# Eight split tiles of sixteen in the second CIN layer, and full tiles in pairs

### What does this kernel compute?

```python
def _cin(x, Ws, bs):                       # x: batch x 32 fields x 32
    h = x
    for i, (W, b) in enumerate(zip(Ws, bs)):     # 128, 128 and 1 outputs
        O = W.shape[0]; H = h.shape[1]
        z = jnp.einsum('bhd,bmd,ohm->bod', h, x, W.reshape(O, H, F))
        z = jax.nn.relu(z + b[None, :, None])
        if i < n_layers - 1:
            half = O // 2
            h, direct = (z[:, :half, :], z[:, half:, :])
        else:
            direct = z
        directs.append(direct)
    return jnp.sum(jnp.concatenate(directs, axis=1), axis=-1)
...
h = jnp.maximum(h @ W_top1 + b_top1, 0.0)
h = jnp.maximum(h @ W_top2 + b_top2, 0.0)
y = h @ W_top3
```

### What was edited?

The list of layer 1's units is replaced. Before, tiles 1, 4, 8, 9, 11, 14 and 15 are split, five full tiles stand alone and four in two pairs (14 units). After, tiles 2, 4, 5, 8, 9, 12, 14 and 15 are split, two full tiles (3 and 13) stand alone and six in three pairs (13 units). `order` still puts layer 0 behind the first eight units; these held tiles 0 to 8 and now hold tiles 0 to 9. One more weight tile is split at the start. The places at which ScalarE and VectorE do a step's other work are counted in units, and now fall on other tiles.

```diff
-L1_UNITS = ((0, 1, PLAIN), (1, 1, CUT), (2, 1, PLAIN), (3, 1, PLAIN),
-            (4, 1, CUT), (5, 1, PLAIN), (6, 2, PLAIN),
-            (8, 1, CUT), (9, 1, CUT), (10, 1, PLAIN), (11, 1, CUT),
-            (12, 2, PLAIN), (14, 1, CUT), (15, 1, CUT))
+L1_UNITS = ((0, 2, PLAIN), (2, 1, CUT), (3, 1, PLAIN),
+            (4, 1, CUT), (5, 1, CUT), (6, 2, PLAIN),
+            (8, 1, CUT), (9, 1, CUT), (10, 2, PLAIN),
+            (12, 1, CUT), (13, 1, PLAIN), (14, 1, CUT), (15, 1, CUT))
```

### What did one profiled run look like?

How to read it: one execution, slowest core, us unless ns; L and a number is a source line. 1 busy time by engine, 2 the same in 40 slices (tenths; PEclk the granted TensorE clock), 3 DMA queues, 4 the chain that set the end, 5 groups by cost and what they waited for, 6 DMA issues and landing times.

```text
span 333.6 us, 3384 instructions; the slowest of 8 cores (323.1 to 333.6 us)
## 1 busy us (share of the span) xinstructions
PE 308.1 (92%) x912; PEld 170.4 (51%) x912; DVE 271.4 (81%) x240; ACT 191.0 (57%) x692; POOL 89.3 (27%) x69
## 2 busy tenths in 40 slices
PE   2753999769999999999999999999999999999997
PEld 1341444235645564556555555565556555655575
DVE  1307396398899999999899989998999899988950
ACT  1111231026587748784778477847774786579623
POOL 4774884038206800681058000000000000000000
PEclk9995999769999999999999999999999999999999
DMA  6576369965994389528951895089506900500000
GB/s 160 164 159 154 75 194 203 208 178 129 228 208 134 75 226 215 141 61 206 225 156 42 228 215 159 6 237 213 170 6 207 228 24 1 189 0 0 3 0 0
DMA packets 18694, 45.27 MB, mean 136 GB/s; under 512 B 4001, under 2 KB 10034, under 8 KB 16626
## 3 DMA queue, kind: packets, MB, share of 16 engines
q1 hardware_dynamic: 15474, 41.48, 48.3%
q0 software_dynamic: 2048, 1.05, 3.3%
q10 hardware_dynamic: 1152, 2.52, 2.5%
HBM read 29.31 MB, written 3.15 MB: 97 GB/s over the span
## 4 chain that ended last, share of the span: by engine, by line
PE 74%; DMA 8%; issue 5%; POOL 4%; SPq 4%; DVE 2%; ACT 2%; DVEq 0%; ACTq 0%
PE Z_odd L690 26%; PE Z_even L690 26%; PE Z L690 14%; POOL gath L378 4%; DMA xs<-fields_scratch 4%; DMA gath<-table,rows_sb 2%; PE G L702 2%; SPq L324 2%; PE S L710 1%; PE Z L670 1%; ACT r L464 1%; PE Z_odd L743 1%; DMA ids_sb<-ids 1%; PE Z L716 1%; PE Z_even L716 1%
## 5 line engine op out<-in xcount | busy, mean ns | idle before, releaser
L378 POOL DMA_INDIRECT gath<-table,rows_sb x64 | 88.8, 1388 | 91.0 <-DMA fields_scratch<-gath 70.5
L416 ACT ACTIVATE high<-raw 128x1024 fp32r<-128x1024 f32 (+1 forms) x64 | 63.4, 1001 | 82.9 <-DVE raw L581 73.0
L581 DVE TENSOR_TENSOR plain<-xs,hs 128x1024 f32<-128x1024 f32 (+1 forms) x56 | 85.3, 1523 | 0.1
L589 DVE TENSOR_TENSOR low<-raw,high 128x1024 fp32r<-128x1024 f32 x56 | 68.4, 1222 | 5.9 <-ACT high L416 5.9
L690 PE MATMUL Z<-plain,w_sb 128*128 128x512 f32 x128 | 64.0, 648 | 8.7 <-DVE plain L581 8.7
L581 DVE TENSOR_TENSOR raw<-xs,hs 128x1024 f32<-128x1024 f32 x56 | 67.5, 1218 | 0.2
L690 PE MATMUL Z_odd<-plain,w_sb 128*128 128x512 f32 x144 | 66.1, 595 | 0.0
L690 PE MATMUL Z_even<-plain,w_sb 128*128 128x512 f32 x144 | 65.8, 594 | 0.0
L453 ACT ACTIVATE direct<-direct 128x32 f32<-128x32 f32 x224 | 47.7, 214 | 0.2
L690 PEld LDWEIGHTS Z<-plain,w_sb 128*128 128x128 f32 x128 | 26.7, 209 | 38.0 <-issue 36.1
L581 DVE TENSOR_TENSOR plain<-xs,y 128x2048 f32<-128x2048 f32 (+1 forms) x18 | 36.6, 2047 | 7.3 <-DMA xs<-fields_scratch 4.1
(11 more groups left out here) (72 smaller groups left out, 214.5 us busy)
## 6 DMA issues: line engine op xcount, KB each, us to landing
xs<-fields_scratch SPq DMA_DIRECT2D x30, 512.0 KB, 9.3
hs<-hs SPq DMA_DIRECT2D x24, 448.0 KB
xf<-fields_scratch SPq DMA_DIRECT2D x16, 256.0 KB
y<-fields_scratch SPq DMA_DIRECT2D x28, 128.0 KB
fields_scratch<-gath SPq DMA_DIRECT2D x24, 128.0 KB, 6.1
w_sb<-w ACTq DMA_DIRECT2D x1, 1024.0 KB
gath<-table,rows_sb POOLq DMA_INDIRECT x64
xq<-fields_scratch SPq DMA_DIRECT2D x8, 128.0 KB
```

Source lines behind the costliest of these rows:

```text
L378: nc.gpsimd.indirect_dma_start(gath[:, slot, g * D:(g + 1) * D], None, table, bass.IndirectOffsetOnAxis(rows_sb[:, at:at + 1], 0)).then_in ...
L416: nc.scalar.activation(to, src, ACT.Copy).then_inc(high_done, 1)
L581: nc.vector.tensor_tensor(to, in0, in1, ALU.mult).then_inc(done[KIND[q]], 1)
L589: nc.vector.tensor_tensor(low[:, place, 0:n, :], raw[:, of, 0:n, :], high[:, place, 0:n, :].bitcast(f32), ALU.subtract).then_inc(low_done, 1)
```

### What were the times without the change?

| what | value |
|---|---|
| time, median of 3 runs | 337.06 us (335.11 to 337.17) |
| span of the profiled execution, slowest core (core 1) | 333.6 us |
| spans of the 8 cores | 323.1 to 333.6 us |
| busy: PE / DVE / ACT / POOL | 308.1 / 271.4 / 191.0 / 89.3 us |
| share of the chain that ended last: PE / DMA / DVE / ACT | 74% / 8% / 2% / 2% |
| DVE's waits for ACT's high part (L589), in all | 5.9 us in 9 |
| DVE's waits ahead of layer 2's product (L602) | 8.3 us in 8 |
| layer 2's six matmuls, one step's time on PE (start to next start) | 0.9 and 0.5 us |
| layer 0's share of a step | 4 full tiles and one folded pair of fp32r matmuls |

### What was expected?

The prediction took VectorE to become the limit in place of TensorE: seven steps 2.8 us longer in all, about 1 us lost in the first step and 0.3 given back in the last, together about +3, 340.0 us, range 335.0 to 344.5.

### Faster or slower?

Change in run time: +4.6%.

The changed kernel takes 349.64 us (median of 4, 348.7 to 351.29) beside 336.59 us before (median of 4, 335.11 to 337.17): ratio 1.0458, 95% interval 1.0406 to 1.0511. It is slower by 13 us.

The account below looks back on a forecast made before the run.

Parts of the forecast that it names:

- TensorE relieved by 0.34 us a step: On TensorE, splitting one more full tile takes 0.34 us off a step of about 34.0 us, 2.7 us over eight steps.
- VectorE's work of 32.7 + 1.07 = 33.8 us a step: VectorE's 32.7 us busy a step before, plus 1.07 us for the products and low part that replace three lone products.
- the third term of that sum: VectorE's wait for ScalarE's high parts, taken as 0.7 us a step and added to 32.7 + 1.07 us.
- the 34.5 us of the sum: VectorE's step, 32.7 + 1.07 + 0.7 us, more than TensorE's 33.7, so VectorE becomes the limit.
- the wait may grow: After layer 0, VectorE has fewer units up to split tile 14 while ScalarE writes hs and direct; no size given.
- 34.4 for 34.0 us a step: Seven steps counted at 34.4 us in place of 34.0, 2.8 us in all, and nothing gained in them.
- The claim behind the sum: VectorE's extra 1.07 us a step uses up its spare time, so it becomes the limit at 34.5 us.
- The loss of about 1 us in the first step: VectorE has no lead yet; the double at the step's head and split tile 9 behind it cost about 1 us.
- the 0.3 us given back in the last: The last step, with no layer 0 beside it, gives back about 0.3 us.
- The other side: VectorE's lead, refilled in each layer 0, covers its longer layer 1; TensorE stays the limit, 2.7 us off, 334.4 us.

### Why was the prediction wrong?

The main cause of the loss is where the new list puts split tiles against ScalarE's work, and not how many there are. A split tile goes from VectorE (raw product) to ScalarE (high part) and back to VectorE (low part). With the new list VectorE stands idle in each step 1.71 us for tile 14's high part and 0.99 us for tile 8's, and with 33.8 us of its own work that makes 36.49 us a step for 34.13, 14 us in six steps. With the same instructions and only these two low parts taken one unit later on VectorE, the step fell to 33.99 us and the time to 331.3 us, about 18 us below the changed kernel and about 3 us below the kernel before, which took 334.4 us beside it.

- The forecast was 340.0 us, slower by 3, with 335.0 to 344.5 as its range; 349.64 us was measured. The direction was right, the size was not, and the time lies outside the range.
- TensorE relieved by 0.34 us a step (a split tile takes it 1.38 us, a full one 1.72): the spacings are the same after, and its busy time fell by 1.5 us in all. It was not the limit after, so this brought nothing.
- VectorE's work of 32.7 + 1.07 = 33.8 us a step: it measured 33.79. Right, to the tenth.
- The failed step is the third term of that sum, VectorE's wait for ScalarE, carried over from before at 0.7 us a step. It measured 2.70 us, and these 2.0 us are the whole difference between the 34.5 us of the sum and the step of 36.49 us. Even for the kernel before, 0.7 was an average with the first and last steps in it: a steady step had 0.47 us. The prediction said that the wait may grow, for the right reason as to tile 14 (fewer units on VectorE between layer 0 and tile 14, while ScalarE writes `hs` and `direct`, layer 0's two halves), and gave it no price: it counted 34.4 for 34.0 us a step, where 36.49 for 34.13 was measured. One part of the reason was off: it had ScalarE wait for layer 0's last matmul, but in the changed kernel `hs` starts straight behind ScalarE's own sums of `direct`. The second wait, at tile 8, it did not see: the first eight units now end in two split tiles, so a raw product of 1.13 us stands where a double of 2.2 us stood between tile 8's product and its low part.
- The signs of both waits stood in the trace before, their sizes only roughly. From tile 11's raw product to tile 14's low part VectorE had 5.7 us of work and still waited 0.47, so a stretch of 4.7 us would have been priced at about 1.5 us, near the measured 1.71. That it comes so near is partly luck: ScalarE's row there lost an idle 0.48 us and gained four sums of 0.85 us. And tile 8's high copy ended at 201.98 us, 0.03 us ahead of the low part that needed it. With 8.2 us of VectorE's work cut to 6.0 and the old row of ScalarE, the price would have been 2.1 us; 0.99 was measured, since the new places also took four sums out of that row (8.14 us before, 7.0 after).
- The claim behind the sum, that the eighth split tile makes VectorE the limit and so costs time, does not hold. With eight split tiles in the old places the ratio to before was 1.0028 (0.9984 to 1.0072). With seven split tiles in the new places the kernel took 349.05 us, as slow as with eight. The 1.14 us that the eighth split tile adds on VectorE went into the 1.46 us a step that it had stood idle before (0.99 ahead of layer 2's product and 0.47 for tile 14), so it was nearly free.
- The loss of about 1 us in the first step, and the 0.3 us given back in the last: neither shows. The second step's first tile starts on TensorE at 86.44 us in place of 87.20, so in these two traces the first step lost nothing. VectorE idled there for a transfer of x anyway, 4.07 us before and 4.88 us after. From the eighth step's first tile to the end it is 41.7 us for 41.6.
- The other side, TensorE staying the limit and 2.7 us gained: once the two low parts were out of the way, TensorE was the limit again and the time 3 us below the kernel before. But a steady step gained 0.14 us and not 0.34, so only 0.8 of these 3 us lie in the six steady steps, and the nearness of the totals is partly luck.

The pairs themselves bring little. What follows a double product starts 2.21 us behind it, what follows two lone ones 2 x 1.14 us behind the first: 0.07 us saved for each pair. The Trainium skill, "Perfetto Trace Analysis", section "Optimizing Scalar/DVE Operations", puts the data-access overhead of a VectorE instruction on SBUF at about 60 ns and advises larger operations where the engine is saturated; the trace agrees with the figure. It also shows the price that the saving had here, since the list that made the pairs also changed which work stands between a product and its low part. The same section says that breaking up instructions may help where ScalarE is not saturated but causes bubbles on other engines. That is the case here, with ScalarE busy 57% of the span; what was tried was reordering, which took away all of the two waits, and no run here shows what breaking up would do.

### What carries over to other kernels?

Where two in-order engines hand tiles back and forth, add up for each handover the first engine's other work until it needs the answer, and the second engine's queue ahead of that answer; where the queue is the longer, the difference is the wait, whatever the busy shares say. A list that only regroups work moves these handovers, and a wait of the old trace is no estimate for the new one: take the durations from the trace, and count both the cover and the queue anew for the new list, as here pieces of ScalarE's queue moved too. A handover that is on time by 0.03 us before the change is the first to look at.

### What was not expected of the hardware?

The waits were steadier than I had thought such queues to be: 1.70 or 1.71 us in nearly every step on ScalarE's high part in three different kernels, and VectorE's 33.79 us of work, read from the changed kernel, together with the waits gave the steps of two other kernels within 0.1 us (36.34 for 36.42 with ScalarE's layer 2 pieces later, 35.34 for 35.35 with layer 0's direct half later). VectorE's instructions of 1.22 us start 1.14 us apart when they stand back to back, so the sum of their durations is 7% more than the time they take. By durations its step before is 14 raw and low parts, 5 lone and 4 double products, and 2.0 us of small ones: 17.1 + 6.1 + 9.1 + 2.0 is 34.3 us. That is more than the step of 34.13 us, in which it stood idle for 1.46 us; its work was 32.7 us.
